# A decoder layer on one core: where the feed-forward network prepares its weights and finds its scales

### What does this kernel compute?

```python
def act_qdq(x):
    scale = jnp.maximum(jnp.max(jnp.abs(x)) / qmax, 1e-12)
    return jnp.clip(jnp.round(x / scale), -qmax - 1.0, qmax) * scale
...
x = act_qdq(x)                               # 8192 x 512
up = act_qdq(x @ lpbq_dequant(w_up).T)       # 8192 x 1536
gate = act_qdq(x @ lpbq_dequant(w_gate).T)   # 8192 x 1536
sig = fixed_qdq_u16(jax.nn.sigmoid(gate))
gate = act_qdq(gate * sig)
o = act_qdq(gate * up)
return o @ lpbq_dequant(w_down).T
```

### Which lines change?

- The stage of the gate and up weights is gone. The gate stage quantises, transposes and splits gate tile 0 ahead of its first block, one gate tile for each output tile in block 0 (j = 0 to 10 turn tile 1 to 11), and one up tile in each of blocks 1 to 12. Its product tiles in PSUM are 4 and no longer 6; `x_in` is rounded and turned back to float in place.
- The tiles `xt_hi`, `xt_lo` are shared by gate and up. The up stage takes block 15 first, whose parts the gate stage has left in place, then blocks 0 to 14, so that its matmuls wait for nothing at the start.
- The small stages for scales are gone. Each scale is found by the same operations at the start of the stage that needs it. The branch that recomputes the maximum of silu (taken only if all gates are low) stands in the up stage.
- In the down stage the GpSimd queue has a memset of 128x1 ahead of the all-reduce.

```diff
 def gate_stage(...):
+        x_in = sb("x_in", [P, 4, D])
-        x_q = sb("x_q", [P, 4, D])
-        xt_hi = [sb(f"xt_hi{u}", [P, K, TB], F32R) for u in range(2)]
-        xt_lo = [sb(f"xt_lo{u}", [P, K, TB], F32R) for u in range(2)]
-        acc = ctx.enter_context(nc.psum_tensor("ga_acc", [P, 6, TB], F32))
+        acc = ctx.enter_context(nc.psum_tensor("ga_acc", [P, 4, TB], F32))
+        w_psum = ctx.enter_context(nc.psum_tensor("ga_w_psum", [P, 2, D], F32))
...
         def _(pe):
+            turn_w(0)
             for k in range(K):
                 transposes(0, k)
             for b in range(NBLK):
                 pe.wait_ge(lo_done, b + 1)
                 for j in range(J):
                     n = b * J + j
-                    if n >= 6:
-                        pe.wait_ge(evacuated, n - 5)
+                    if b == 0 and j + 1 < J:
+                        turn_w(j + 1)
+                    if b == 0:
+                        pe.wait_ge(w_lo_done, j + 1)
+                    if n >= 4:
+                        pe.wait_ge(evacuated, n - 3)
...
                         transposes(b + 1, j - 4)
+                    if j == 8 and 1 <= b <= J:
+                        turn_w(J + b - 1)
...
         def _(dve):
+            nc.vector.tensor_reduce(part[:, :], x_top[:, :], AX, ALU.max).then_inc(reduced, 1)
+            quantise(0)
+            quantise(1)
+            low_w(0)
+            dve.wait_ge(everywhere, 1)
...
             for b in range(NBLK):
                 for j in range(J):
+                    if b == 0 and j + 1 < J:
+                        low_w(j + 1)
+                    if b == 0 and j + 2 < J:
+                        quantise(j + 2)
...
+                    if j == 5 and 1 <= b <= J:
+                        quantise(J + b - 1)
+                    if j == 10 and 1 <= b <= J:
+                        low_w(J + b - 1)
 def up_stage(...):
+    ORDER = [NBLK - 1, *range(NBLK - 1)]
...
         def _(pe):
             for b in range(NBLK):
-                pe.wait_ge(lo_done, b + 1)
+                wait(pe, lo_done, b)
...
 def product_top_stage(...):
         def _(act):
+            act.wait_ge(us_done, 3)
...
         def _(dve):
+            nc.vector.tensor_reduce(part[:, :], up_top[:, :], AX, ALU.max).then_inc(reduced, 1)
+            dve.wait_ge(everywhere, 1)
+            nc.vector.tensor_scalar(us[:, :], total[:, :], 1.0 / QMAX, 1e-12, ALU.mult, ALU.max).then_inc(us_done, 1)
+            dve.wait_ge(us_done, 1)
+            nc.vector.reciprocal(ms[:, 3:4], us[:, :]).then_inc(us_done, 1)
+            nc.vector.tensor_tensor(ms[:, 7:8], ms[:, 6:7], us[:, :], ALU.mult).then_inc(us_done, 1)
 def down_stage(...):
         def _(pool):
             nc.gpsimd.memset(half[:, :], -0.5).then_inc(s["half_set"], 1)
+            pool.wait_ge(s["reduced"], 1)
+            nc.gpsimd.partition_all_reduce(total[:, :], part[:, :], P, RMAX).then_inc(s["everywhere"], 1)
```

More of the change, by code:

```diff
@@ L1162, in _ @@
             norm(N - 1, 1, 32 * NB - 16)
[L1165 to L1273, removed]
@@ L1276, in scale_stage @@
[L1276 to L1306, removed]
@@ L1309, in gate_stage @@
-def gate_stage(nc, ident, x_in, x_loaded, x2, gate, xt_kept, wg_hi, wg_lo, xs, gate_top, gate_max, NBLK):
+def gate_stage(nc, ident, x_top, x2, gate, xt_kept, w_gate, w_up, wg_hi, wg_lo, wu_hi, wu_lo, xt_hi, xt_lo, xs, gate_top, gate_max, NBLK):
     K = D // P
@@ L1333, in gate_stage, with weight, load_x, load_w @@
         x_stored = [sem(f"x_stored{u}") for u in range(2)]
+        w_loaded = [sem(f"w_loaded{u}") for u in range(2)]
+        w_topped, w_scaled, w_inverted, w_rounded = sem("w_topped"), sem("w_scaled"), sem("w_inverted"), sem("w_rounded")
+        w_dequant, w_turned, w_hi_done, w_lo_done = sem("w_dequant"), sem("w_turned"), sem("w_hi_done"), sem("w_lo_done")
         block = ctx.enter_context(nc.Block())
+        def weight(w):
+            return (w_gate, wg_hi, wg_lo, w) if w < J else (w_up, wu_hi, wu_lo, w - J)
         @block.sync
         def _(sp):
-            def load(b):
-                sp.wait_ge(x_rounded, b)
+            def load_x(b):
+                wait(sp, turned, b * K)
                 sp.dma_start(x_in[:, :, :], x2[b]).then_inc(x_loaded, 16)
-            load(1)
+            def load_w(w):
+                src, hi, lo, r = weight(w)
+                if w >= 2:
+                    sp.wait_ge(w_rounded, w - 1)
+                sp.dma_start(w_in[:, w % 2, :], src[r, :, :]).then_inc(w_loaded[w % 2], 16)
+            load_w(0)
+            load_x(0)
+            load_w(1)
+            load_w(2)
+            load_w(3)
+            load_x(1)
             for b in range(NBLK):
@@ L1346, in _ @@
                 for g in range(NG):
+                    if b == 0:
+                        for w in ((4, 5, 6, 7), (8, 9, 10, 11), (12, 13))[g]:
+                            load_w(w)
                     sp.wait_ge(topped, b * J + 4 * g + 4)
                     sp.dma_start(gate[b, :, 4 * g:4 * g + 4, :], stage[:, g, :, :]).then_inc(stored[g], 16)
-                    if g == 0 and b + 2 < NBLK:
-                        load(b + 2)
+                    if g == 1 and b + 2 < NBLK:
+                        load_x(b + 2)
+                    if g == 1 and b >= 1 and b + 13 < 2 * J:
+                        load_w(b + 13)
             for g in range(NG):
@@ L1364, in transposes, with turn_w @@
                 for t in range(4):
-                    last = nc.tensor.transpose(turn[:, k % 2, t * P:(t + 1) * P], x_q[:, t, k * P:(k + 1) * P], ident[:, :])
+                    last = nc.tensor.transpose(turn[:, k % 2, t * P:(t + 1) * P], x_in[:, t, k * P:(k + 1) * P], ident[:, :])
                 last.then_inc(turned, 1)
+            def turn_w(w):
+                pe.wait_ge(w_dequant, w + 1)
+                if w >= 2:
+                    pe.wait_ge(w_lo_done, w - 1)
+                for k in range(K):
+                    last = nc.tensor.transpose(w_psum[:, w % 2, k * P:(k + 1) * P], w_deq[:, w % 2, k * P:(k + 1) * P], ident[:, :])
+                last.then_inc(w_turned, 1)
+            turn_w(0)
             for k in range(K):
@@ L1399, in high, with high_w @@
                 nc.scalar.activation(xt_hi[b % 2][:, :, :], xt_int[:, b % 2, :, :], ACT.Copy).then_inc(hi_done, 1)
+            def high_w(w):
+                src, hi, lo, r = weight(w)
+                act.wait_ge(w_turned, w + 1)
+                nc.scalar.activation(hi[:, :, r * P:(r + 1) * P], w_psum[:, w % 2, :].rearrange("p (k m) -> p k m", k=K), ACT.Copy).then_inc(w_hi_done, 1)
+            high_w(0)
+            act.wait_ge(xs_done, 3)
             round_x(0)
@@ L1413, in _ @@
                         act.wait_ge(stored[j // 4], b * 16)
-                    nc.scalar.activation(stage[:, j // 4, j % 4, :], acc[:, n % 6, :], ACT.Copy, scale=xs[:, 1:2]).then_inc(evacuated, 1)
+                    nc.scalar.activation(stage[:, j // 4, j % 4, :], acc[:, n % 4, :], ACT.Copy, scale=xs[:, 1:2]).then_inc(evacuated, 1)
                     if j in (4, 5, 6, 7) and more:
@@ L1418, in _ @@
                         high(b + 1)
+                    if j == 9 and 1 <= b <= J:
+                        high_w(J + b - 1)
+        @block.gpsimd
+        def _(pool):
+            pool.wait_ge(reduced, 1)
+            nc.gpsimd.partition_all_reduce(total[:, :], part[:, :], P, RMAX).then_inc(everywhere, 1)
         @block.vector
@@ L1429, in low, with grouped, spread, quantise @@
                 nc.vector.tensor_tensor(xt_lo[b % 2][:, :, :], xt_int[:, b % 2, :, :], xt_hi[b % 2][:, :, :], ALU.subtract).then_inc(lo_done, 1)
+            def grouped(tile):
+                return tile.rearrange("p (g e) -> p g e", e=QBLOCK)
+            def spread(tile, w):
+                return tile[:, w % 2, :].unsqueeze(2).broadcast_to([P, G, QBLOCK])
+            def quantise(w):
+                dve.wait_ge(w_loaded[w % 2], 16 * (w // 2 + 1))
+                nc.vector.tensor_reduce(w_top[:, w % 2, :], grouped(w_in[:, w % 2, :]), AX, ALU.max, apply_absolute_value=True).then_inc(w_topped, 1)
+                dve.wait_ge(w_topped, w + 1)
+                if w >= 2:
+                    dve.wait_ge(w_dequant, w - 1)
+                nc.vector.tensor_scalar(w_scale[:, w % 2, :], w_top[:, w % 2, :], 1.0 / WQMAX, 1e-12, ALU.mult, ALU.max).then_inc(w_scaled, 1)
+                dve.wait_ge(w_scaled, w + 1)
+                nc.vector.reciprocal(w_inv[:, w % 2, :], w_scale[:, w % 2, :]).then_inc(w_inverted, 1)
+                dve.wait_ge(w_inverted, w + 1)
+                nc.vector.tensor_tensor(grouped(w_int[:, w % 2, :]), grouped(w_in[:, w % 2, :]), spread(w_inv, w), ALU.mult).then_inc(w_rounded, 1)
+                dve.wait_ge(w_rounded, w + 1)
+                if w >= 2:
+                    dve.wait_ge(w_turned, w - 1)
+                nc.vector.tensor_tensor(grouped(w_deq[:, w % 2, :]), grouped(w_int[:, w % 2, :]), spread(w_scale, w), ALU.mult).then_inc(w_dequant, 1)
```

(148 more changed lines are left out.)

159 lines of the change are left out of this document (45 added, 114 removed).

### What did one profiled run look like?

One profiled execution on the slowest core, in us unless ns is written; L12 is line 12 of the kernel. 1 busy time (PEld: TensorE's weight loads), 2 busy tenths in 40 slices (PEclk: granted clock), 3 DMA queues, 4 the chain that ended last, 5 costly groups with the idle time before them and its releaser, 6 DMA issues. The chain is left out here.

```text
span 4177.3 us, 91103 instructions
## 1 busy us (share of the span) xinstructions
PE 3707.9 (89%) x38672; PEld 3005.0 (72%) x38672; DVE 2640.1 (63%) x4548; ACT 1647.8 (39%) x2002; POOL 729.2 (17%) x598
## 2 busy tenths in 40 slices
PE   6999999999999599999994899997999970199999
PEld 5777777777777477777773788886888850188887
DVE  3666666666666556776678455554666648666666
ACT  3333333333232233333331333443666659833332
POOL 1222222222222211111110000000111200022222
PEclk9999999999999799999996999998999985599999
DMA  2111111111110212222222333333677659855552
GB/s 77 33 39 39 46 38 38 38 48 38 34 36 28 88 51 67 83 69 69 67 71 91 112 138 137 138 135 132 258 264 257 252 226 415 329 210 220 200 216 76
DMA packets 158128, 512.21 MB, mean 123 GB/s; under 512 B 30544, under 2 KB 30544, under 8 KB 129616
## 3 DMA queue, kind: packets, MB, share of 16 engines
q1 hardware_dynamic: 157776, 507.06, 33.5%
HBM read 322.46 MB, written 184.55 MB: 121 GB/s over the span
## 5 line engine op out<-in xcount | busy, mean ns | idle before, releaser
L1826 PE MATMUL dn_acc<-ffn_wd_hi,dn_o_hi 128*128 128x512 f32 x768 | 300.1, 391 | 56.6 <-DVE dn_o_lo L1853 56.6
L1535 PE MATMUL up_acc<-up_xt_hi,ffn_wu_hi 128*128 128x512 f32 x768 | 299.6, 390 | 24.2 <-DVE up_xt_lo L1588 24.2
L1378 PE MATMUL ga_acc<-ga_xt_hi,ffn_wg_hi 128*128 128x512 f32 x768 | 306.3, 399 | 5.0 <-DVE ga_xt_lo L1429 5.0
L1378 PE MATMUL ga_acc<-ga_xt_hi,ffn_wg_lo 128*128 128x512 f32 x768 | 300.7, 392 | 0.0
L1826 PE MATMUL dn_acc<-ffn_wd_lo,dn_o_hi 128*128 128x512 f32 x768 | 299.8, 390 | 0.0
L1826 PE MATMUL dn_acc<-ffn_wd_hi,dn_o_lo 128*128 128x512 f32 x768 | 299.7, 390 | 0.0
L1378 PE MATMUL ga_acc<-ga_xt_lo,ffn_wg_hi 128*128 128x512 f32 x768 | 299.6, 390 | 0.0
L1535 PE MATMUL up_acc<-up_xt_lo,ffn_wu_hi 128*128 128x512 f32 x768 | 299.4, 390 | 0.0
L1535 PE MATMUL up_acc<-up_xt_hi,ffn_wu_lo 128*128 128x512 f32 x768 | 299.2, 390 | 0.0
L1440 DVE TENSOR_REDUCE ffn_gate_max<-ga_stage 128x1 f32<-128x512 f32 x192 | 131.6, 685 | 261.8 <-ACT ga_stage L1414 261.8
L522 POOL TENSOR_SCALAR_AFFINE_SELECT a_p_t<-a_p_t 128x1024 f32<-128x1024 f32 x128 | 173.5, 1379 | 597.4 <-ACT a_p_t L448 597.4
(11 more groups left out here) (284 smaller groups left out, 9616.5 us busy)
## 6 DMA issues: line engine op xcount, KB each, us to landing
gate<-ga_stage SPq DMA_DIRECT2D x48, 1024.0 KB, 3.9
up_g_in<-gate SPq DMA_DIRECT2D x48, 1024.0 KB, 7.0
up<-up_stage SPq DMA_DIRECT2D x48, 1024.0 KB, 4.8
ffn_u_in<-up SPq DMA_DIRECT2D x48, 1024.0 KB, 19.5
ffn_u_in<-up SPq DMA_DIRECT2D x14, 3072.0 KB, 10.7
silu<-up_h_int SPq DMA_DIRECT2D x48, 512.0 KB, 2.6
ffn_h_in<-silu SPq DMA_DIRECT2D x48, 512.0 KB, 19.7
ffn_h_in<-silu SPq DMA_DIRECT2D x14, 1536.0 KB, 6.8
```

The costliest lines, as they stand in the source:

```text
L1378: mm = nc.tensor.matmul(acc[:, n % 6, :], w[:, k, j * P:(j + 1) * P], x[:, k, :], start=(k == 0 and m == 0), stop=(k == K - 1 and m == 2))
L1535: mm = nc.tensor.matmul(acc[:, n % 8, :], w[:, k, j * P:(j + 1) * P], x[:, k, :], start=(k == 0 and m == 0), stop=(k == K - 1 and m == 2))
L1826: mm = nc.tensor.matmul(acc[:, n % 4, :], o[:, n % 2, j, :], w[:, j, :], start=(j == 0 and m == 0), stop=(j == J - 1 and m == 2))
```

### How long did it take before?

| | us |
|---|---|
| median of 3 runs | 4181.07 (4167.27 to 4182.28) |
| the profiled execution | 4179.02 |
| its span in the profile | 4177.3 |
| TensorE busy in the span | 3707.9 (89%) |
| VectorE busy | 2640.1 (63%) |
| ScalarE busy | 1647.8 (39%) |
| GpSimd busy | 729.2 (17%) |

### Did it help?

New time over old: 0.9832, so faster.

| | before | after |
|---|---|---|
| median, us | 4181.67 (4167.27 to 4184.17, 4 runs) | 4110.6 (4101.05 to 4111.89, 4 runs) |
| the profiled execution, us | 4179.02 | 4101.05 |
| its span | 4177.3 | 4099.3 |

The ratio is 0.9832, with a 95% interval of 0.9805 to 0.9859: 71 us faster, 59 to 82 by the interval. The profiled execution of the kernel after is the fastest of its four; the other three stand near 4111.

What follows compares the result with a forecast made beforehand. TensorE was taken as busy all the time at 2.4 GHz inside the gate stage, so only time around the stages could be won: 19 + 17 + 5 + 2 = 43 us, giving 4138 us, range 4120 to 4157.

Steps and rivals of the forecast that it cites:

- what leaves the path ahead of the gate stage: First scale to first gate product, 86.5 us: only scale, two tiles and 12 us for block 0 stay, 63 us saved.
- what block 0 gives back: Gate stage's block 0: output tiles wait for weight tiles, 6 us each, 72 us for twelve against 34.6, 38 us lost.
- the up tiles in blocks 1 to 12: Gate stage: twelve up tiles put four transposes each into full blocks, about 0.5 us each, 6 us lost.
- The feared way to end slower: Blocks 1 to 12: TensorE stalls, clock drops, 5 us a block, 60 us lost, 4198 us; chance of slower 0.03.
- the step from gate to up: Between gate and up: of 24.2 us TensorE idle only drain and barrier stay, about 7 us; 17 us saved.
- from the end of up to down: After up: loads issued at stage start save 5 us before first pt_u_abs; two small stages gone ahead of down, 2 us.

### Why was the prediction right in its direction and too small in its size?

**What the change won.** The kernel became 71 us faster, not 43, and the range ended at 4120 us where 4110.6 was measured. The main cause of the gain is that nearly all of the gate and up weights' preparation now stands beside products: without the rest of the change the new gate stage made the kernel 36.5 us faster, and its trace has 602.3 us from the first scale's reduction to the last gate product where the kernel before has 640.1. The remainder of the change alone, with the weights' stage as before, made it 25.3 us faster, and 27.9 us in its trace. The two, 66.2 us by the traces, make up the 65.7 us by which the feed-forward network became shorter. Of the 22.7 us by which that exceeds the forecast, 19.2 are in the gate stage.

**Right: what leaves the path ahead of the gate stage.** The prediction kept the first scale, two weight tiles and 12 us of preparing block 0 ahead of the first gate product and so took 63 us off; from the first scale's reduction to that product the traces have 86.5 us before and 23.2 after, 63.3 less.

**Wrong: what block 0 gives back.** This is the step that failed. The prediction put each output tile of block 0 at 6 us, as VectorE's work on a weight tile, plus its two reductions of a product, plus the round trip of the next weight tile through TensorE (turn) and ScalarE (high part). That made 72 us for twelve tiles, 38 more than a block of products. Block 0, from its first product to ScalarE's reading of its twelfth product tile, took 56.8 us against 37.2 before, 19.6 more. The round trip isn't added, it hides almost whole. The timeline of the kernel after, one tile of VectorE in block 0:

```profile
2271.90 0.68 DVE L1351 TENSOR_REDUCE ga_w_top<-ga_w_in 128x16 f32<-128x512 f32 x1
2272.61 0.17 DVE L1355 TENSOR_SCALAR ga_w_scale<-ga_w_top 128x16 f32<-128x16 f32 x1
2272.82 0.25 DVE L1357 RECIPROCAL ga_w_inv<-ga_w_scale 128x16 f32<-128x16 f32 x1
2273.11 0.69 DVE L1359 TENSOR_TENSOR ga_w_int<-ga_w_in,ga_w_inv 128x512 int16<-128x512 f32 x1
2273.84 0.69 DVE L1363 TENSOR_TENSOR ga_w_deq<-ga_w_int,ga_w_scale 128x512 f32<-128x512 int16 x1
2274.45 0.68 DVE L1393 TENSOR_REDUCE ffn_gate_max<-ga_stage 128x1 f32<-128x512 f32 x1
2275.04 0.68 DVE L1394 TENSOR_REDUCE ffn_gate_top<-ga_stage 128x1 f32<-128x512 f32 x1
2275.91 0.69 DVE L1368 TENSOR_TENSOR ffn_wg_lo<-ga_w_psum,ffn_wg_hi 128x512 fp32r<-128x512 f32 x1 [0.19 <-ACT ffn_wg_hi L1301]
2276.52 0.68 DVE L1351 TENSOR_REDUCE ga_w_top<-ga_w_in 128x16 f32<-128x512 f32 x1
```

From one `ga_w_top` to the next 4.62 us pass, 4.53 of them in these eight operations. As soon as `ga_w_deq` is written TensorE turns it and ScalarE reads it, and in that time VectorE reduces the product of the tile before; it then waits 0.19 us for ScalarE, no more (in the whole block it waits longer for ScalarE's high part twice, 1.84 us at the start and 0.73 near the end). The prediction's 3 us for VectorE's work on a tile came out right by luck: it was 74.5 us divided by 24 tiles, and the first 9.8 of these us held no tile. In the stage of before a tile took VectorE 2.6 us; in block 0 its six operations on one add up to 3.17. Two experiments bear this out from both sides: with the maximum, scale and reciprocal left out for ten tiles (1.1 us busy each) the block became 9.8 us shorter, and with a third of TensorE's products left out, 12.4 us of its work, only 3.9 us.

TensorE isn't without effect, and that goes with its clock, granted 0.90 over block 0. It fell after gaps in which TensorE had no work: 4.96 us ahead of the block and then twice 2.04. Behind each of these three gaps most of the next twelve products of 128x512 came 0.43 us apart (1.2 GHz), where those of the tile after came 0.23 apart (2.4 GHz). The timeline of the kernel after, TensorE around the first gap of 2.04 us, then VectorE's two longer waits for a product tile:

```profile
2249.51 0.66 PE L1255 MATMUL ga_w_psum<-ident,ga_w_deq 128*128 128x128 f32 x4 [2.04 <-DVE ga_w_deq L1363]
...
2250.93 0.63 PE L1273 MATMUL ga_acc<-ffn_xt_hi,ffn_wg_hi 128*128 128x512 f32 x1
2251.35 0.63 PE L1273 MATMUL ga_acc<-ffn_xt_lo,ffn_wg_hi 128*128 128x512 f32 x1
...
2255.25 0.40 PE L1273 MATMUL ga_acc<-ffn_xt_hi,ffn_wg_lo 128*128 128x512 f32 x1
2255.49 0.39 PE L1273 MATMUL ga_acc<-ffn_xt_hi,ffn_wg_hi 128*128 128x512 f32 x1
```

```profile
2245.04 0.69 DVE L1393 TENSOR_REDUCE ffn_gate_max<-ga_stage 128x1 f32<-128x512 f32 x1 [1.53 <-ACT ga_stage L1320]
...
2265.49 0.69 DVE L1393 TENSOR_REDUCE ffn_gate_max<-ga_stage 128x1 f32<-128x512 f32 x1 [1.19 <-ACT ga_stage L1320]
```

Both waits end with the product tile of a slow group. With the third product left out only one wait of 0.27 us is left of them, which is most of the 3.9 us. The length of a gap alone doesn't decide whether the clock falls: in that kernel TensorE had four gaps of 2.1 to 2.2 us in block 0, and only one of them was followed by slow products.

**Right, nearly: the up tiles in blocks 1 to 12.** The prediction had 6 us for the transposes and no stalls. From the first to the last gate product the stage grew by 24.8 us; less 19.6 in block 0 that leaves 5.2. The feared way to end slower, stalls of TensorE through four PSUM tiles in place of six, did not come: in a window of 100 us of these blocks TensorE is busy for all 100 at the full clock, with VectorE at 61 us and ScalarE at 41.

**Right: the step from gate to up.** Forecast 17 us, measured 17.3: with the parts of block 15 already in place TensorE starts its first up product 7.2 us after the start of the last gate product, where before it was 24.6 us, 24.2 of them idle until VectorE had written the low part. In the kernel with the new gate stage and all that follows as before the gap is 24.9 us; in the one with the old gate stage and all that follows new it is 6.9.

**Too small: from the end of up to down.** Forecast were 7 us, of which 5 by the time of ScalarE's first operation on loaded data (`pt_u_abs`); it was 10.3 us. That it came near is partly luck, as that first operation came only 2.3 us sooner behind the last up product (19.2 for 21.5). The larger part was gained behind it, because the loads started earlier by more than ScalarE did. The first line below is that of the kernel before from 3425 to 3640 us, the second of the kernel after from 3358 to 3560 us, GB/s in 40 equal parts of each window:

```profile
GB/s 0 62 416 415 418 421 409 420 414 409 424 407 413 418 414 410 423 414 416 419 411 418 415 410 415 418 415 418 421 411 421 412 424 412 419 418 415 26 0 49
```

```profile
GB/s 243 410 429 414 415 414 421 417 412 419 416 406 412 422 418 409 423 413 419 413 417 419 415 410 422 417 414 413 421 415 416 416 419 414 422 422 410 353 8 52
```

Each kernel moves 78.96 MB there at about 415 GB/s without a pause. Before, the loads were issued from 7.8 us after the reduction of the up maxima on, behind two small stages; now they are issued with it: 7.4 us gained by the last `pt_u_abs` (2.3 ahead of the first, 5.1 from the first to the last, 186.8 to 181.7). What shrank between the first and the last is ScalarE's waiting for loads (us in total, times, longest; before, then after):

```profile
ACT pt_u_abs L1689 <- DMA ffn_u_in<-up: 23.6, 13, 18.4
```

```profile
ACT pt_u_abs L1725 <- DMA ffn_u_in<-up: 0.7, 3, 0.2
```

The longest of the first line stands ahead of the first `pt_u_abs`, so 5.2 us of waits before are 0.7 us after. In the kernel after ScalarE is busy for 182.97 of the 184 us from 3369 to 3553, so in this stage it is now as tight as the loads. The other 2.9 us are the small stages ahead of down: its first operation stands 6.5 us behind the start of the last `pt_u_abs`, and no longer 9.4. The memset ahead of the all-reduce cost next to nothing: the all-reduce starts 0.25 us after the reduction that it waits for.

**Not foreseen: the code ahead.** The two profiled executions lie 78.0 us apart, 65.7 in the feed-forward network and 12.3 ahead of it, in self attention and cross attention, whose instructions did not change. The medians lie 71 us apart, 59 to 82 by the interval, so that more than the network's 66 us was gained isn't clear of noise. In eight traces of six kernels the network started between 2216.1 and 2232.7 us, and in two executions of the kernel after at 2216.1 and 2226.0. Self attention ended at 1413.5 and 1413.0 us in two executions of before and at 1405.6 us in both of after, but the other kernels don't show it to follow the program: on one chip four kernels, with the old and the new gate stage, ended it at 1411.7 to 1414.9 us, on another two with the new one at 1403.6 and 1405.6. On which chips the first traces of before and after were taken isn't known, so program and chip can't be told apart here. TensorE's waits for nothing that the profile shows, ahead of one group of self attention's matmuls, go along: 28.4 and 28.1 us before, 23.8 and 26.5 after, 24.5 to 29.9 in the others. They could be instructions that arrive late; the profile doesn't say so. The Trainium skill, page "Runtime: NRT & Kernel Launch", section "Instruction fetch mechanics", says that a taken branch to a target outside of the fetched window forces a fetch before execution goes on. No run here shows such a fetch or placed the code on purpose, and what moves the end of self attention by up to 11 us stays open.

### What carries over to other kernels?

When work is moved beside products, find the engine whose own queue is the longest for one tile and take its operations as the pace; a round trip through other engines is added only as far as that queue has nothing else to do in the meantime. Where loads and an engine are about equally long in a stage, count from the start of its first load too, not only from its first operation: here loads issued 8 us sooner ended the stage's last operation 7.4 us sooner, though its first came only 2.3 us sooner. And compare the stretches that a change touches by themselves: here they repeated within 0.5 us, while the code ahead moved by up to 17 us.

### What did the runs show of the hardware?

The all-reduce over the partitions on GpSimd, an operation of 0.38 us, started 6.0 us after the reduction of the up maxima in the kernel before (3425.54 to 3431.51), in an idle stretch of the DMA engines. In the kernel after, where the loads of product_top run at the same time, it started 9.7 us after (3358.44 to 3368.12). The timeline of the kernel after, GpSimd:

```profile
3368.12 0.38 POOL L1734 PARTITION_ALL_REDUCE pt_total<-pt_part  x1 [39.30 <-issue]
```

Over the eight traces this delay is 5.8 to 6.0 us in the three where the loads wait for a small stage (before, twice, and the new gate stage with all that follows as before), and 8.7 to 10.7 us in the five where the loads run alongside (after, twice, the old gate stage with all that follows new, and the two variants of the kernel after with less work for VectorE or for TensorE in block 0). Where GpSimd has had no other work than a memset since its last all-reduce, as at the end of product_top, the all-reduce starts within 0.5 us of its reduction. What it waits for in the long cases the profile doesn't name. That it is some 3 us longer goes with the loads at 415 GB/s alongside, but in the same kernels it also stands in a larger stage, so that the loads are the cause isn't shown. Whatever its cause, the longer delay is why the first `pt_u_abs` came only 2.3 us sooner.
